# Fewer padding groups, x kept in SBUF, stores moved, and a histogram with digits of 64 and 98 in a two-layer graph network kernel

**Profiler page.** The page is one execution under the profiler, slowest core; times in us unless marked ns, Lnnn a source line. Parts: engine busy times, 40 slices in busy tenths (PEclk is TensorE's granted clock), DMA queues, the critical chain, the costliest instruction groups (busy, mean ns, idle before and its releaser), DMA issues. The chain is left out here.

```text
span 5063.0 us, 121193 instructions
## 1 busy us (share of the span) xinstructions
PE 4460.6 (88%) x35220; PEld 3803.0 (75%) x35221; DVE 4083.4 (81%) x8618; ACT 3007.8 (59%) x4292; POOL 3047.4 (60%) x3190
## 2 busy tenths in 40 slices
PE   6788888888888888820799989999999999999999
PEld 5688888888888888820788847777777777777777
DVE  9788888888888888848999967777777777777776
ACT  4366666666666666623999965555555555555554
POOL 0177777777777777740000037777777777777774
PEclk9999999999999999965899999999999999999999
DMA  9855545455544444492200046666666656656665
GB/s 399 298 137 138 138 135 137 138 137 134 136 133 137 133 133 136 134 93 15 64 0 0 0 139 157 157 159 155 159 159 156 159 155 159 159 155 159 156 158 139
DMA packets 1034447, 701.74 MB, mean 139 GB/s; under 512 B 802602, under 2 KB 841508, under 8 KB 1034412
## 3 DMA queue, kind: packets, MB, share of 16 engines
q1 hardware_dynamic: 694988, 323.53, 27.3%
q0 software_dynamic: 127392, 275.49, 17.9%
q10 hardware_dynamic: 212032, 102.30, 6.9%
HBM read 548.06 MB, written 152.93 MB: 138 GB/s over the span
## 5 line engine op out<-in xcount | busy, mean ns | idle before, releaser
L1168 POOL DMA_INDIRECT g_q<-q_d,g_aux x1612 | 1531.9, 950 | 1255.6 <-DMA q_d<-g_q 764.4
L598 POOL DMA_INDIRECT rec_d<-rec,place x1563 | 1510.4, 966 | 703.0 <-issue 471.9
L1410 ACT ACTIVATE g_hid<-g_q 128x512 f32<-128x512 f32 x808 | 506.4, 627 | 948.8 <-DVE g_q L1278 924.8
L720 PE MATMUL lk<-thirds_s,low_words 128*128 128x196 bf16 x9408 | 1064.2, 250 | 0.0
L635 DVE TENSOR_REDUCE look<-lk 128x18 f32<-128x882 f32 x784 | 841.4, 1073 | 142.0 <-PE lk L720 137.0
L1278 DVE TENSOR_TENSOR g_q<-g_hp,g_q 128x512 f32<-128x512 f32 x808 | 556.3, 688 | 482.7 <-DMA g_q<-q_d,g_aux 351.8
L1499 PE MATMUL g_hp<-pw_words 128*128 x3232 | 872.3, 392 | 0.0
L720 PEld LDWEIGHTS lk<-thirds_s,low_words 128*128 128x128 bf16 x9408 | 865.0, 109 | 1.0
L1511 PE MATMUL g_ap<-g_hid,g_oh 128*128 128x256 f32 x3232 | 839.0, 382 | 15.8 <-DVE agg L1292 13.0
L715 PE MATMUL lk<-mask,hx 122*128 122x441 bf16 x1568 | 557.6, 356 | 239.3 <-ACT low_words L219 182.8
L1292 DVE TENSOR_TENSOR agg<-agg,g_ap 128x256 f32 x1616 | 669.6, 414 | 96.7 <-DVE agg L1292 30.6
(11 more groups left out here) (256 smaller groups left out, 5767.4 us busy)
## 6 DMA issues: line engine op xcount, KB each, us to landing
low_row<-rows_d SPq DMA_DIRECT2D x392, 256.0 KB
g_ea<-rec_d SPq DMA_DIRECT2D x404, 128.0 KB, 3.0
g_lrow<-low_row_d SPq DMA_DIRECT2D x202, 256.0 KB
rec<-in_ea ACTq DMA_DIRECT2D x196, 256.0 KB
rec_d<-pad ACTq DMA_DIRECT2D x49, 960.0 KB, 12.6
hx_row<-rows_d SPq DMA_DIRECT2D x392, 98.0 KB
g_q<-q_d,g_aux POOLq DMA_INDIRECT x1612, 4.1
rec_d<-rec,place POOLq DMA_INDIRECT x1563
```

What stands on the lines that cost most here:

```text
L598: pool.indirect_dma_start(rec_d, bass.IndirectOffsetOnAxis(ap=place[0:n, at, j:j + 1], axis=0), rec[0:n, at, j, :], None).then_inc(s_sc[at ...
L720: mm = pe.matmul(to[:, (1 + s * HEADS) * NB:(1 + (s + 1) * HEADS) * NB], low_two[:, par, s, slots], thirds_s[:, third, s, :], start=False, ...
L1168: pool.indirect_dma_start(qg[:, par, j, :], None, q_d, bass.IndirectOffsetOnAxis(ap=aux[:, par, j, 1:2].bitcast(I32), axis=0)).then_inc(s_ ...
```

**Timings so far.**

- time, median of 3: 5061.69 us
- profiled execution: time, span: 5065.95 us, 5063.0 us
- PE, PEld, DVE busy: 88%, 75%, 81% of the span
- ACT, POOL busy: 59%, 60%
- data moved: 701.74 MB, mean 139 GB/s
- data rate from 60 to 120 us, DMA share: 418 GB/s, 1.02
- granted TensorE clock, mean: 0.972
- scatter of the second stage (POOL): 1563 issues, 1510.4 us busy, 471.9 us of issue between them

**Task.**

```
h = relu(layernorm(x))
x = x + L0(h)      # h @ W, edge scores, softmax over the edges of each source,
                   # weights alpha_n, messages summed by destination, + bias
h = relu(layernorm(x))
x = x + L1(h)      # relu([h[src], h[dst], edge_attr] @ W1 + b1) @ W2 + b2, summed by source
```

**Patch.** It has seven parts. (1) Padding tiles: 202 groups of slots in place of 204 (1,616 tiles for 1,632). (2) The fills: 101 transfers of 640 KB in place of 68 of 960 KB; 52 of them on SP (26 before and 26 after the first groups' loads) where 19 were, and 49 on ACT as before. (3) h is stored by one transfer of 3.2 MB in the second stage, after its last load, in place of 49 stores in the first. (4) The histogram's digits are 64 (low) and 98 (high), and the counting rounds run behind the blocks of h: round 2 goes with step 3. The transposes and products of the last blocks stand ahead of the last round. (5) The four loads of the softmax are of 56, 54, 50 and 42 groups in place of 51 each. (6) The sum of x and the first layer stays in SBUF (`kept`), its store and its five loads are gone. (7) The last group of messages has 2 pairs of tiles in place of 4.

```diff
-NGS = -(-EG // 4) * 4
+NGS = EG
-FILL = 24
+FILL = 16
+QUARTERS = (56, 54, 50, 42)
@@ first stage, sync
-                    for k in range(EARLY):
+                    for k in range(EARLY // 2):
                         fill(sp, k)
-                    def store(it):
-                        sp.wait_ge(s_ev, it + 1)
-                        sp.dma_start(h_d...[bass.ds(it, 1), :, :]..., xs[:, bass.ds(it, 1), :]...).then_inc(s_hs, 16)
...
                     load_group(sp, 0, 0)
                     load_group(sp, 1, 1)
-                    with sp.Fori(0, NB) as it:
-                        store(it)
+                    for k in range(EARLY // 2, EARLY):
+                        fill(sp, k)
@@ first stage, vector
+                    v.tensor_scalar(bits[2], src_p, LB - 1, None, ALU.bitwise_and)
+                    v.tensor_scalar(bits[3], src_p, 6, None, ALU.arith_shift_right).then_inc(s_sb, 1)
+                    v.wait_ge(s_sb, 1)
+                    v.tensor_copy(low_half_src[:, :, :].rearrange("p g j -> p (g j)"), bits[2]).then_inc(s_half, 1)
...
-                        v.tensor_tensor(oh_low[:, par, :, :, :], of.unsqueeze(2).to_broadcast([P, FOUR, P, G]), ...
+                        v.tensor_tensor(oh_low[:, par, :, :, :], of.unsqueeze(2).to_broadcast([P, FOUR, LB, G]), ...
...
-                    v.tensor_copy(deg[:, :], cnt[:, PRE:PRE + NB]).then_inc(s_deg, 1)
+                    for s in range(2):
+                        ins = v.tensor_copy(deg[s * LB:(s + 1) * LB, :], cnt[0:LB, PRE + s:PRE + HB:2])
+                    ins.then_inc(s_deg, 1)
@@ first stage, tensor (FOUR, LB, HB = 4, P // 2, 2 * NB)
-                                mm = pe.matmul(cnt[:, PRE:PRE + NB], oh_low[:, par, k, :, j], oh_high[:, par, k, j, 0:NB],
+                                mm = pe.matmul(cnt[0:LB, PRE:PRE + HB], oh_low[:, par, k, :, j], oh_high[:, par, k, j, :],
...
-                    pairs(pe, step, NB - 3)
-                    step(NB - 3, 0)
+                    step(0, 0)
+                    step(1, 1)
+                    step(2, 0)
+                    step(3, 0, 2)
+                    with pe.Fori(2, NB // 2) as i:
+                        step(i * 2, 1, i * 2 - 1)
+                        step(i * 2 + 1, 0, i * 2)
+                    step(NB - 1, 1, NB - 2)
+                    count(NB - 1, 0)
...
-                    step(NB - 2, 1, last=True)
-                    step(NB - 1, 0, last=True)
@@ second stage, sync
+                    sp.dma_start(h_d.rearrange("(b p) d -> p b d", p=P), xs[:, :, :]).then_inc(s_hs, 16)
+                    sp.wait_ge(s_hs, 16)
@@ second normalisation
-                    v.tensor_tensor(x2[:, bs, :], x2[:, bs, :], hh[:, bs, :], ALU.add).then_inc(s_xa, 1)
+                    v.tensor_tensor(kept[:, bs, :], x2[:, bs, :], hh[:, bs, :], ALU.add).then_inc(s_xa, 1)
@@ messages
-                    for u in range(PG):
+                    for u in range(TAIL_U if last else PG):
@@ output
-                    sp.dma_start(x2[:, parts[k]:parts[k + 1], :], rows_of(x2_d, parts[k], parts[k + 1])).then_inc(s_in[k], 16)
```

More of the change, by code:

```diff
@@ L63 @@
 BIG, FAR = 3.0e38, -1.0e30
-assert TILES % (2 * FILL) == 0 and NG == 4 * NB and R_END <= P and NGS % 4 == 0 and TAIL_U > 0 and 0 < REST <= GE
+assert TILES % FILL == 0 and NG == 4 * NB and R_END <= P and sum(QUARTERS) == NGS and TAIL_U > 0 and 0 < REST <= GE and 0 < TAIL_U < 4
 def pairs(eng, body, n):
@@ L125, in build @@
     h_d = dram("h_d", (NODES_P, D), F32)
-    x2_d = dram("x2_d", (NODES_P, D), F32)
     xb_d = dram("xb_d", (NODES_P, D), F32)
@@ L227, in build @@
             with ExitStack() as ctx:
-                FOUR, HB = 4, NB + 1
+                FOUR, LB, HB = 4, P // 2, 2 * NB
                 iota_i = sb("iota_i", [P, P], I32, ctx)
@@ L247, in build @@
                 pick = sb("pick", [P, NB], F32, ctx)
-                oh_low = sb("oh_low", [P, 2, FOUR, P, G], BF16, ctx)
+                oh_low = sb("oh_low", [P, 2, FOUR, LB, G], BF16, ctx)
+                low_half_src = sb("low_half_src", [P, NG, G], BF16, ctx)
+                high_half_two = sb("high_half_two", [P, NG, G, 2], BF16, ctx)
                 oh_high = sb("oh_high", [P, 2, FOUR, G, HB], BF16, ctx)
@@ L257, in build @@
                 s_oh1, s_hist = sem("round_onehots_ready"), sem("round_counted")
-                s_dig = sem("source_digits_cast")
+                s_dig, s_half = sem("source_digits_cast"), sem("source_half_digits_cast")
                 s_h, s_t, s_hT, s_mm = sem("h_ready"), sem("h_turned"), sem("hT_ready"), sem("product_ready")
@@ L332, in _ @@
                     v.wait_ge(s_int, 16)
+                    v.tensor_scalar(bits[2], src_p, LB - 1, None, ALU.bitwise_and)
+                    v.tensor_scalar(bits[3], src_p, 6, None, ALU.arith_shift_right).then_inc(s_sb, 1)
+                    v.wait_ge(s_sb, 1)
+                    v.tensor_copy(low_half_src[:, :, :].rearrange("p g j -> p (g j)"), bits[2]).then_inc(s_half, 1)
                     v.tensor_scalar(bits[0], src_p, P - 1, None, ALU.bitwise_and)
                     v.tensor_scalar(bits[1], src_p, 7, None, ALU.arith_shift_right).then_inc(s_sb, 1)
-                    v.wait_ge(s_sb, 1)
+                    v.wait_ge(s_sb, 2)
                     v.tensor_copy(low_src[:, :, :].rearrange("p g j -> p (g j)"), bits[0]).then_inc(s_dig, 1)
@@ L340, in onehots @@
                             v.wait_ge(s_hist, it - 1)
[L341 to L344, removed]
+                        of = low_half_src[:, bass.ds(it * FOUR, FOUR), :]
+                        v.tensor_tensor(oh_low[:, par, :, :, :], of.unsqueeze(2).to_broadcast([P, FOUR, LB, G]),
+                                        iota_g[:, 0:LB, :].unsqueeze(1).to_broadcast([P, FOUR, LB, G]), ALU.is_equal)
+                        of = high_half_two[:, bass.ds(it * FOUR, FOUR), :, :].rearrange("p k j s -> p (k j) s")
                         v.tensor_tensor(oh_high[:, par, :, :, :].rearrange("p k j (a s) -> p (k j) a s", s=2),
@@ L348, in onehots @@
                                         .to_broadcast([P, FOUR * G, HB // 2, 2]), ALU.is_equal).then_inc(s_oh1, 1)
-                    v.wait_ge(s_dig, 2)
+                    v.wait_ge(s_half, 2)
                     onehots(0, 0)
@@ L353, in _ @@
                     v.wait_ge(s_flat, 16)
+                    v.wait_ge(s_dig, 2)
                     s_of, d_of = flat_i[:, 0, :], flat_i[:, 1, :]
@@ L423, in count, with step @@
                         mm.then_inc(s_hist, 1)
-                    def step(it, par, last=False):
+                    def step(it, par, round_of=None):
                         pe.wait_ge(s_h, it + 1)
@@ L429, in step @@
                         pe.transpose(tp[:, 0:P], hb[:, :], ident[:, :]).then_inc(s_t, 1)
-                        if not last:
-                            count(it + 2, par)
+                        if round_of is not None:
+                            count(round_of, par)
                         pe.wait_ge(s_hT, it + 1)
@@ L466, in _ @@
                     act.wait_ge(s_sb, 1)
+                    act.activation(high_half_two[:, :, :, :].rearrange("p g j s -> p (g j) s"), col(bits[3], P, NG * G, 2), ACT.Copy
+                                   ).then_inc(s_half, 1)
+                    act.wait_ge(s_sb, 2)
                     act.activation(high_two[:, :, :, :].rearrange("p g j s -> p (g j) s"), col(bits[1], P, NG * G, 2), ACT.Copy
@@ L501, in _ @@
                     step(0)
-                    with act.Fori(1, NB - 5) as it:
+                    with act.Fori(1, NB - 4) as it:
                         step(it)
@@ L506, in _ @@
                     for s in range(2):
-                        step(NB - 5 + s)
+                        step(NB - 4 + s)
                         far = act.activation(low_two[:, 0, s, :], low_row[:, 0, s, :], ACT.Abs, bias=minus_part[:, 0:1])
@@ L510, in _ @@
                     act.wait_ge(s_far, 1)
-                    step(NB - 3)
                     step(NB - 2)
+                    step(NB - 1, last=True)
                     near_of(act, 0, 0)
-                    step(NB - 1, last=True)
             with ExitStack() as ctx:
@@ L553, in _ @@
                         load(i * 2 + 1, 1)
-                    sp.wait_ge(s_hs, 16 * NB)
+                    sp.dma_start(h_d.rearrange("(b p) d -> p b d", p=P), xs[:, :, :]).then_inc(s_hs, 16)
+                    sp.wait_ge(s_hs, 16)
                     sp.wait_ge(s_xb, 1)
@@ L765, in build @@
             with ExitStack() as ctx:
-                CH = 4
-                SC = S // CH
+                CH = len(QUARTERS)
+                bounds = [G * sum(QUARTERS[:k]) for k in range(CH + 1)]
                 fld = agg_flat[:, 0:S * FW].rearrange("p (s f) -> p s f", f=FW)
@@ L804, in _ @@
                     for k in range(CH):
-                        sp.dma_start(fld[:, k * SC:(k + 1) * SC, :].rearrange("p (i t) f -> p i (t f)", t=2),
```

(62 more changed lines are left out.)

2 lines of the change are left out of this document (removed).

**Effect.** New time over old: 1.0113, so slower.

The kernel became slower: 5119.44 us (median of 4, 5118.57 to 5120.03) against 5062.34 us (median of 4), a ratio of 1.0113 with a 95% interval of 1.0097 to 1.0129. The prediction was 5027 us, with 5043 us as the upper end.

What follows compares the result with a forecast made beforehand. It took VectorE to bound the first stage's rounds and SP's stores of h its end. The first stage's 22 us with 3, 4.7, 3.4 and 2 us later made 35 us, giving 5027 us, range 5010 to 5043.

Steps and rivals of the forecast that it cites:

- The named danger: First stage: the 98-column products make TensorE the limit of a round, which returns 10 us; called a smaller danger.
- The forecast rounds: First stage: VectorE's new shapes take about 1.2 and 1.8 us, so a round takes near 3.0 us for 3.26.
- 12 less 3: First stage: shorter rounds gain 12 us in 49 rounds; two more digit passes and a cast give back 3.
- The end of the first stage: Without the stores of h, which hold SP until 213.7 us, the second stage begins 21 to 25 us earlier.
- the forecast 195: Fills before the scatter: 78 MB in place of 82 at 404 to 418 GB/s is over near 195 us.
- this rival: Fills take half as long again, scatter starts near 245 us, about 5067 us; any slower result had 0.03.
- The fourth stage: 24 products a group, 2.34 us a group, so 4.7 us saved for two groups.
- the scans: Softmax: one per cent fewer slots and a smaller last part give 3 us.
- the end of the messages: Last messages: two pairs of tiles fewer at 1.72 us, 3.4 us saved.
- x kept in SBUF: Kept x saves 2 us, as TensorE sets both places.
- The store of h under the scatter: Second stage: the h store hides under the scatter, so it costs nothing.

**Why the prediction was wrong.**

The main cause of the 57 us: each histogram product with 64 weight columns, 16 bytes apart in SBUF, and 98 moving columns takes 127 ns, where one with 128 weight columns at the same step and 49 moving ones took 67 ns. 32 products a round then take 4.1 us in place of 2.1, TensorE and not VectorE sets the round, and it goes from 3.10 to 4.97 us. Over the 47 rounds of the loop that is 88 us; the other parts of the change end the first stage 15.9 us earlier (measured with the digits of 128 and 49 put back), which leaves the 72 us by which the second stage begins later. The rest of the kernel gives back 18 us. With the digits alone put back the kernel took 5031.15 us, 30 us faster than the kernel before.

The Trainium skill, "TensorE: Matmul & The Clock Gate", section "Weight-path perf modes — Fast Weight Load (FWL) and DoubleRow", says that weights load in a faster way when there are exactly 128 of them and they aren't FP32, with the columns packed or strided; the traces agree on the 128: at the 16-byte step a product took 88 ns with 128 columns and 209 ns with 112. Below 128 each further column at the 16-byte step cost 1.7 ns. The Trainium skill, "TensorE: Matmul & The Clock Gate", section "LDWEIGHTS (loading the stationary operand)", gives columns / 1.2 ns, an estimate of 53 ns for 64; the 51 ns a product of the 64 columns side by side at the full level agree with it, and the measured 1.7 ns a column is twice its rate. But that rate was measured at the lower level alone, so how much of the factor is the step's and how much the clock's is open; the step's part is shown only by the two layouts at one level (88 and 127 ns). The Trainium skill, "SBUF — State Buffer", section "Door 1: The DMA port swizzle (why `[64,N]` ≈ `[32,N]`)", says that accesses that stay in one 16-byte line run at full bandwidth and each that goes to a new line pays; the two layouts of the 64 columns agree with it, while the 128 columns, with the same step, did not pay in the same way. That this line is what acts here is inferred from the one pair of layouts; no other step was run, and the 64 columns at this step were not run at the full level.
- *The named danger had the right place and the wrong size.* That the 98-column products make TensorE the limit was priced at 10 us, without a row for it. In the one round with 128 weight columns at the lower level, 98 moving columns alone did make TensorE the limit, with 3.41 us a round where VectorE's pace is 2.84: an estimate of 28 us over 49 rounds. The slow load adds the step from 3.41 to 4.97 us, an estimate of 73 us over the 47 rounds of the loop; together they stand 88 us above the rounds of 3.10 us.
- *VectorE.* Forecast 1.2 and 1.8 us, measured 1.22 and 1.79. (The two rows it was read from give 0.52 ns an element and 0.15 us fixed; the 0.56 and 0.1 of the text would give 1.9 us for the second.) The forecast rounds were sums, 3.0 for 3.26 us; on the timeline neighbouring instructions overlap a little, and with 128-column loads and the full clock the round was 2.84 in place of 3.10, the same gain. That kernel took 5022.86 us, 8 us less than 5031.15, where 9 were forecast (12 less 3). The nearness is luck: its second stage began 11.2 us earlier and its first scatter 7.1, and it needed the full clock, which the forecast did not reckon with. At the lower level its round of 3.41 us would have lost to the old digits' 3.10, by an estimate of 15 us.
- *The end of the first stage.* Forecast: without the stores of h the block ends near 200 us less the rounds' gain. Measured: 198.3 us with the digits put back, although the last round ends 3.1 us later there, as the rounds now run behind the blocks; 187.1 us with the 128-column loads and the full clock, 27 us earlier than before the change.
- *The fills.* The fear that rows of 5,120 bytes cost as much as ones of 7,680 didn't come true. With 128-column loads the transfers ran at 421 GB/s from 120 to 180 us, where they had run at 404 before; they were nearly idle (a share of 0.06) from 194 to 198 us, near the forecast 195, and the first scatter came at 205.3 us for 229.8. (The 5067 us given for this rival add up to 5064: the scatter at 245 in place of 229.8 us, less the 13 us of the later parts.)
- *The rest.* The fourth stage fell by 5.6 us (4.7 forecast), the scans by 1.9 (3), the end of the messages by 3.7 (3.4), and x kept in SBUF shows as 2.1 us at its two places (2). The 4.0 us between the first and the last gather were not forecast: the 1,612 gathers took 1528.1 us of GpSimd in place of 1531.9, which covers them, and why they were shorter is open. In all 18 us where 13 were forecast, which the products' 88 us outweigh. The store of h under the scatter cost nothing that shows: the scatter took 1985.9 us for 1987.0.

**What to carry to other kernels.**

A weight load below 128 columns is not always a cheaper one: compare the loads' own rows and look at the layout in memory before you narrow a stationary operand, and if its columns are interleaved, try keeping it 128 wide, even with columns that nobody reads (here that edit alone turned 5119 into 5023 us, part of it by a clock that rose with it). When a change takes work from the engine that sets the pace, price the other engine's new shape from a row that has that shape in both operands; if no row has it, its cost is the widest term of the range. A round has a second limit close behind the first: here TensorE was busy for 57.80 of 60 us while VectorE set the pace, so a doubled product could not stay hidden. Before you compare two prices of TensorE, check the clock level by an instruction that both kernels share: one shape at 0.42 and at 0.27 us means two levels, whatever the column of the clock says.

**What was not expected of the hardware.**

- At a 16-byte step and the lower clock level, 112 weight columns cost 209 ns a product and 128 cost 88.
- 64 bf16 weight columns side by side cost 88 ns a product at the lower level, the same 64 with 16 bytes between them 127.
- 98 moving columns in place of 49 cost 4 ns a product behind a load of 64 columns at a 16-byte step, and 21 ns behind one of 128, both at the lower level.
- A VectorE comparison of 2,048 bf16 elements took 2.28 us when its first operand repeated one element along the innermost dimension, and 1.22 us when that dimension ran over 8 different elements: the same 2.28 us as 4,096 elements in the other form.
- TensorE stayed at its lower clock level up to 294.5 us in the changed kernel, though busy without a gap from 60 to 280 us. In the kernel with the weight columns side by side, TensorE waited 1.7 us in each round of 3.9 at the full level and the clock fell and rose again and again (granted 0.89 of full from 60 to 180 us); the same 32 products took 1.63 us at the full level and 2.82 at the lower.
